# Choice logits as eight more columns, residual in PSUM, 64x64 probability blocks in a two-layer tower

**Profile.** The page is one execution under the profiler, slowest core; times in us unless marked ns, Lnnn a source line. Parts: engine busy times, 40 slices in busy tenths (PEclk is TensorE's granted clock), DMA queues, the critical chain, the costliest instruction groups (busy, mean ns, idle before and its releaser), DMA issues.

```text
span 231.4 us, 4344 instructions
## 1 busy us (share of the span) xinstructions
PE 211.2 (91%) x1533; PEld 159.8 (69%) x1533; DVE 160.9 (70%) x373; ACT 134.0 (58%) x235; POOL 79.5 (34%) x75
## 2 busy tenths in 40 slices
PE   7599899998757999899999999999999889889993
PEld 2257577766656887688888888888887465469973
DVE  4574573588897598978787878787885676594323
ACT  5283456887567556676767676767693242445520
POOL 0004982024246100053526262626244643470000
PEclk9999999999999999999999999999999999999999
DMA  6999405957670000423232414120200000000003
GB/s 175 296 355 303 172 0 112 195 107 148 132 225 0 3 0 3 110 79 80 101 99 86 104 78 107 74 93 0 91 3 0 3 1 0 0 0 3 0 0 91
DMA packets 28065, 19.83 MB, mean 86 GB/s; under 512 B 23696, under 2 KB 25040, under 8 KB 27920
## 3 DMA queue, kind: packets, MB, share of 16 engines
q1 hardware_dynamic: 28048, 19.61, 30.2%
HBM read 15.90 MB, written 3.70 MB: 85 GB/s over the span
## 4 chain that ended last, share of the span: by engine, by line
PE 71%; DVE 14%; DMA 5%; POOL 3%; ACT 2%; issue 2%; SPq 1%; DVEq 0%; ACTq 0%
PE banks L585 17%; PE banks L587 16%; PE banks L586 16%; DMA x_in<-x_cols 3%; PE banks L935 3%; PE banks L696 3%; PE banks L609 2%; DMA rel_sb<-rel_dram 2%; PE banks L593 2%; POOL rstd L282 2%; PE banks L957 2%; DVE xn L1055 1%; PE banks L599 1%; PE banks L747 1%; DVE onehot L1303 1%
## 5 line engine op out<-in xcount | busy, mean ns | idle before, releaser
L478 ACT ACTIVATE banks<-banks,b 128x512 f32<-128x512 f32 x64 | 40.5, 663 | 20.1 <-PE banks L587 17.8
L1152 DVE TENSOR_TENSOR hid_lo<-banks,hid_hi 128x512 fp32r<-128x512 f32 x64 | 40.9, 680 | 0.0
L308 POOL TENSOR_TENSOR w_lo<-raw,w_hi 128x1024 fp32r<-128x1024 f32 x8 | 19.2, 2406 | 42.2 <-ACT w_hi L489 41.6
L1161 DVE CAST hid_hi<-banks 128x512 fp32r<-128x512 f32 x32 | 21.9, 685 | 16.2 <-ACT banks L478 16.2
L585 PE MATMUL banks<-xt_hi,w_hi 128*128 128x512 f32 x64 | 25.9, 404 | 1.0 <-DVE hid_lo L1152 0.9
L599 PE MATMUL banks<-idle 128*128 128x512 bf16 x94 | 25.0, 406 | 1.2 <-DVE idle L992 1.2
L326 POOL TENSOR_TENSOR acc<-acc,scaled 128x512 f32<-128x512 f32 x15 | 19.4, 1290 | 18.3 <-DVE scaled L1207 18.1
L587 PE MATMUL banks<-xt_hi,w_lo 128*128 128x512 f32 x64 | 25.2, 394 | 0.0
L587 PE MATMUL banks<-hid_hi,w_lo 128*128 128x512 f32 x64 | 25.2, 394 | 0.0
L586 PE MATMUL banks<-hid_lo,w_hi 128*128 128x512 f32 x64 | 25.2, 394 | 0.0
L586 PE MATMUL banks<-xt_lo,w_hi 128*128 128x512 f32 x64 | 25.2, 394 | 0.0
(11 more groups left out here) (198 smaller groups left out, 427.1 us busy)
## 6 DMA issues: line engine op xcount, KB each, us to landing
raw<-moe SPq DMA_DIRECT2D x8, 512.0 KB, 4.8
comb_bc<-comb_dram SPq DMA_DIRECT2D x8, 512.0 KB, 4.3
m<-moe SPq DMA_DIRECT2D x1, 2060.0 KB, 8.9
rel_dram<-pos_sb SPq DMA_DIRECT2D x8, 256.0 KB, 3.1
rel_sb<-rel_dram SPq DMA_DIRECT2D x16, 128.0 KB, 3.4
x_in<-x_cols SPq DMA_DIRECT2D x2, 512.0 KB, 6.2
rel_dram<-pads SPq DMA_DIRECT2D x4, 256.0 KB, 7.2
qw<-qkv_w SPq DMA_DIRECT2D x1, 768.0 KB, 9.1
```

Of the source, the lines that this page charges most:

```text
L308: pool.tensor_tensor(w_lo[j][:], raw[j][:], w_hi[j][:].bitcast(F32), ALU.subtract)\
L478: act.activation(bank[ft][:], bank[ft][:], ACT.Silu, bias=b1[j][:, ft:ft + 1]).then_inc(S["silu"], 1)
L1152: dve.tensor_tensor(hid_lo[:, c, ft], bank[ft][:], hid_hi[:, c, ft].bitcast(F32), ALU.subtract)\
L1161: dve.tensor_copy(hid_hi[:, c, 2 * pair + 1], bank[2 * pair + 1][:]).then_inc(S["h_hi"], 1)
```

**Timings so far.**

- time, median of 3 runs: 233.57 us (231.68 to 234.35)
- the profiled execution's own time: 233.91 us
- its span: 231.4 us
- busy: PE, PEld: 211.2 us (91%), 159.8 us (69%)
- busy: DVE, ACT, POOL: 160.9 us (70%), 134.0 us (58%), 79.5 us (34%)
- chain that ended last, by engine: PE 71%, DVE 14%, DMA 5%, POOL 3%, ACT 2%
- mean granted TensorE clock: 0.998

**Reference program.**

```
# h: (16, 64, 128), the output of the first layer
X = layernorm(h)
h = h + softmax(X @ X.T) @ X               # self-attention inside each image, no weights
X = layernorm(h)
S = softmax(X @ Wg)                        # Wg: 128 x 8; the choice logits are X @ Wg
G, I = top_k(S.T, 16)                      # each of 8 experts chooses 16 tokens of an image
h = h + scatter_add(I, G * expert(X[I]))   # 128 -> 256 -> 128 with gelu
```

**Change tried.** Layer normalisation subtracts a mean and multiplies by `rstd`, so the choice logits of a token are `rstd` times the product of the unnormalised token with a `Wg` whose column means are subtracted. The changed kernel appends that centred `Wg` to the identity (`ident_g`, 136 columns): turning the sum then gives, beside the 128 features of a tile, its eight unscaled logits. They go through the first normalisation as columns of `xn_g` and through the attention product; the residual with its eight columns is added in PSUM by a product of the identity with the copy `h2_g`. Two tiles of 136 columns share a PSUM bank. The probabilities are kept as 64 columns a tile, are divided by their sum before they are transposed, and are transposed and multiplied as 64x64 blocks. The second transpose, its copy and the products with `Wg` are gone; the logits are shifted by their maximum and then multiplied by `rstd`. The split of the second layer's weights (`u1_hi`, `u1_lo`) is issued during the first expert instead of behind the last one.

```diff
@@ -36,6 +36,7 @@
 E1, F1 = 8, 256
 CAP = L * 2 // E1
 SLOT = 2 * CAP
+XG = X + E1
 EPS = 1e-5
 E_CAP = float(np.exp(40.0))
 MASKED = -1000.0 * HD ** 0.5
...
@@ -117,7 +118,9 @@
         m1 = sb(ctx, "m1", E1, RAW1)
         idle = sb(ctx, "idle", 512, dt=BF16)
         spare = sb(ctx, "spare", 4)
-        s_prob = sb(ctx, "s_prob", NT, P)
+        s_prob = sb(ctx, "s_prob", NT, L)
+        ones = sb(ctx, "ones", P)
+        ident_g = sb(ctx, "ident_g", XG)
         ident = cst[:, IDENT:IDENT + P]
 
 
...
@@ -167,7 +170,9 @@
 
         with ExitStack() as sec:
             s_shift = sb(sec, "s_shift", NT, L)
-            s_pt = sb(sec, "s_pt", NT, P)
+            s_pt = sb(sec, "s_pt", NT, L)
+            h2_g = sb(sec, "h2_g", NT, XG)
+            xn_g = sb(sec, "xn_g", NT, XG)
             s_row = sb(sec, "s_row", 3, NT)
             x4t = sb(sec, "x4t", NT, P)
             choice = sb(sec, "choice", 4, NT, E1)
...
@@ -184,6 +189,12 @@
             y_g = sb(sec, "y_g", NT, E1, SLOT)
             y_nat = sb(sec, "y_nat", NT, 2, X)
             c_mat = sb(sec, "c_mat", NT, 2, P)
+
+        def tile_in_bank(t):
+            return bank[2 + t // 2][:, t % 2 * XG:(t % 2 + 1) * XG]
+
+        def tiles_in_banks(c):
+            return banks[:, 2 + 2 * c:4 + 2 * c, 0:2 * XG].rearrange("p b (t x) -> p b t x", t=2)
 
         block = ctx.enter_context(nc.Block())
 
...
@@ -297,7 +308,8 @@
                 rstd_of(0, c)
             low_third(1)
             low_third(2)
-            pool.memset(s_prob[:], 0.0).then_inc(S["zeros_made"], 1)
+            pool.memset(ones[:], 1.0 / X).then_inc(S["ones_made"], 1)
+            pool.tensor_copy(ident_g[:, 0:X], ident).then_inc(S["ident_copied"], 1)
 
             pool.wait_ge(S["h_ready"], 2)
             for t in range(NT):
...
@@ -325,6 +337,12 @@
                 pool.wait_ge(S["acc"], 2 + 2 * e + c)
                 pool.tensor_tensor(acc[:, c], acc[:, c], scaled[:, c], ALU.add).then_inc(S["acc"], 1)
 
+            pool.wait_ge(S["u1_hi"], 1)
+            pool.wait_ge(S["router"], 3)
+            for n in range(4):
+                pair = slice(2 * n, 2 * n + 2)
+                pool.tensor_tensor(u1_lo[:, pair], m1[:, pair, 0:F1], u1_hi[:, pair].bitcast(F32), ALU.subtract)\
+                    .then_inc(S["u1_lo"], 1)
             pool.wait_ge(S["acc_start"], 2)
             pool.nop().then_inc(S["acc"], 2)
             with pool.Fori(0, 3) as i:
...
@@ -335,17 +353,9 @@
             for c in range(2):
                 accumulate(6, c)
             accumulate(7, 0)
-            for c in range(2):
-                rstd_of(2, c)
-            pool.wait_ge(S["u1_hi"], 1)
-            for n in range(4):
-                pair = slice(2 * n, 2 * n + 2)
-                if n == 2:
-                    pool.wait_ge(S["self_probs"], 4)
-                pool.tensor_tensor(u1_lo[:, pair], m1[:, pair, 0:F1], u1_hi[:, pair].bitcast(F32), ALU.subtract)\
-                    .then_inc(S["u1_lo"], 1)
-            for c in range(2):
-                rstd_of(3, c)
+            for k in (2, 3):
+                for c in range(2):
+                    rstd_of(k, c)
             for c in range(2):
                 tiles = slice(c * TH, (c + 1) * TH)
                 pool.wait_ge(S["xn_hi"], c + 1)
...
@@ -494,6 +504,8 @@
             for c in range(2):
                 act.wait_ge(S["h1_turned"], c + 1)
                 act.activation(acc[:, c], bank[5 + c][:], ACT.Copy).then_inc(S["acc_start"], 1)
+            act.wait_ge(S["in_moe1"], 16)
+            act.activation(u1_hi[:], m1[:, :, 0:F1], ACT.Copy).then_inc(S["u1_hi"], 1)
             silus(0, 1, 0)
             act.wait_ge(S["router"], 1)
             act.activation(rt[:, 9, 0:NT], rt[:, 8, 0:NT], ACT.Tanh, scale=0.5).then_inc(S["router"], 1)
...
@@ -508,8 +520,6 @@
             silus(7, 1, 1)
 
             act.activation(spare[:, 0:1], mhalf[:, 0:1], ACT.Exp).then_inc(S["table"], 1)
-            act.wait_ge(S["in_moe1"], 16)
-            act.activation(u1_hi[:], m1[:, :, 0:F1], ACT.Copy).then_inc(S["u1_hi"], 1)
 
             def copy_turned(n, b, c):
                 act.wait_ge(S["turned"], n + 1)
...
@@ -518,39 +528,39 @@
 
             for c in range(2):
                 act.wait_ge(S["ln_stats"], 2 * NT + (c + 1) * TH)
-                act.activation(h_a[:, c * TH:(c + 1) * TH].rearrange("p t x -> p (t x)"), bank[4 + c][:], ACT.Copy)\
+                act.activation(h2_g[:, c * TH:(c + 1) * TH].rearrange("p (b t) x -> p b t x", t=2), tiles_in_banks(c), ACT.Copy)\
                     .then_inc(S["h2_ready"], 1)
             for c in range(2):
                 copy_turned(4 + c, 6 + c, c)
-
-            act.wait_ge(S["zeros_made"], 1)
             for c in range(2):
                 tiles = slice(c * TH, (c + 1) * TH)
                 act.wait_ge(S["self_shift"], c + 1)
-                for b2 in range(2):
-                    rows = slice(b2 * L, (b2 + 1) * L)
-                    act.activation(s_prob[rows, tiles, b2 * L:(b2 + 1) * L], s_shift[rows, tiles], ACT.Exp)\
-                        .then_inc(S["self_probs"], 1)
-            for c in range(2):
+                act.activation(s_prob[:, tiles], s_shift[:, tiles], ACT.Exp).then_inc(S["self_probs"], 1)
+            for c in range(2):
+                tiles = slice(c * TH, (c + 1) * TH)
                 act.wait_ge(S["self_turned"], c + 1)
-                act.activation(s_pt[:, c * TH:(c + 1) * TH].rearrange("p t j -> p (t j)"), bank[2 + c][:], ACT.Copy)\
+                act.activation(s_pt[:, tiles].rearrange("p t j -> p (t j)"), bank[c][:, 0:TH * L], ACT.Copy)\
                     .then_inc(S["self_pt"], 1)
-
-
-            for c in range(2):
-                copy_turned(6 + c, c, c)
+            def copy_h3(c):
+                act.activation(h_b[:, c * TH:(c + 1) * TH].rearrange("p (b t) x -> p b t x", t=2),
+                               tiles_in_banks(c)[:, :, :, 0:X], ACT.Copy).then_inc(S["h3_ready"], 1)
+
+            act.wait_ge(S["ln_stats"], 3 * NT + TH)
+            copy_h3(0)
+            act.wait_ge(S["choice_shift"], 1)
+            copy_h3(1)
 
             def high_tokens(c):
                 tiles = slice(c * TH, (c + 1) * TH)
                 act.wait_ge(S["ln_out"], 3 * NT + (c + 1) * TH)
                 act.activation(xn_hi[:, tiles], xn[:, tiles], ACT.Copy).then_inc(S["xn_hi"], 1)
 
-            high_tokens(0)
             act.wait_ge(S["choice"], 1)
             act.activation(choice[:, 1], choice[:, 0], ACT.Exp).then_inc(S["choice"], 1)
-            high_tokens(1)
+            high_tokens(0)
             act.wait_ge(S["choice_turned"], 1)
             act.activation(st[0:NT * E1, 0], bank[3][0:NT * E1, 0:P], ACT.Copy).then_inc(S["choice_t"], 1)
+            high_tokens(1)
             act.activation(spare[:, 1:2], mhalf[:, 0:1], ACT.Gelu).then_inc(S["table"], 1)
             for g in range(4):
                 act.wait_ge(S["gather_full"], g + 1)
...
@@ -801,8 +811,11 @@
                     pe.wait_ge(S["h1_ready"], NT)
                     turn(1, 1, 7, xn)
                     turn_h1(1)
+                    pe.wait_ge(S["ones_made"], 1)
+                    mm(bank[4][:, NT * E0:NT * E0 + E1], ones[:], sml[:, WG1:WG1 + E1], start=True, stop=True)\
+                        .then_inc(S["gate_mean_full"], 1)
                     pe.wait_ge(S["h_lo"], 1)
-                    keep_busy(5, 0)
+                    keep_busy(4, 0)
                     pe.wait_ge(S["xt_lo"], 4)
                 w = slice(t * P, (t + 1) * P)
                 last = three(bank[4][:, t * E0:(t + 1) * E0], xt_hi[:, w], xt_lo[:, w], wg_hi[:], wg_lo[:])
...
@@ -830,17 +843,19 @@
             def tile_of(src, t):
                 return src[:, t // TH, t % TH * P:(t % TH + 1) * P]
 
-            pe.wait_ge(S["acc"], 2 + 2 * (E0 - 1))
-            for t in range(TH, NT):
-                mm(bank[5][:, t % TH * P:(t % TH + 1) * P], tile_of(acc, t), ident, start=t == TH, stop=False)
+            def turn_sum(src, c, first=True, last=True):
+
+                for t in range(c * TH, (c + 1) * TH):
+                    done = mm(tile_in_bank(t), tile_of(src, t), ident_g[:], start=first and t % 2 == 0, stop=last and t % 2 == 1)
+                return done
+
+            pe.wait_ge(S["gate_centered"], 1)
+            pe.wait_ge(S["ident_copied"], 1)
             pe.wait_ge(S["acc"], 2 + 2 * (E0 - 1) + 1)
-            for t in range(TH):
-                last = pe.transpose(bank[4][:, t * P:(t + 1) * P], tile_of(acc, t), ident)
-            last.then_inc(S["acc_turned"], 1)
+            turn_sum(acc, 0).then_inc(S["acc_turned"], 1)
+            turn_sum(acc, 1, last=False)
             pe.wait_ge(S["y_scaled"], 2 + 2 * E0)
-            for t in range(TH, NT):
-                last = mm(bank[5][:, t % TH * P:(t % TH + 1) * P], tile_of(scaled, t), ident, start=False, stop=t == NT - 1)
-            last.then_inc(S["acc_turned"], 1)
```

(134 more changed lines are left out.)

**Forecast.** The chain of short steps between the first expert layer and the transposed choice bounds: 4.9 us saved less 1.7 lost is 3.2, less about 0.4 for hand-overs, 2.8; 233.57 - 2.8 = 230.8 us, range 229.3 to 233.0.

**Outcome.** Change in run time: -1.3%.

The changed kernel takes 230.36 us as a median (229.94 to 231.68) against 233.58 before, a ratio of 0.987 with a 95% interval of 0.983 to 0.991. In a second session it took 231.22 us against 234.04, a ratio of 0.990 (0.985 to 0.994). The profiled execution of the first session has a span of 229.8 us and a time of 231.68, the longest of its four; that of the second has a span of 228.5. Both are shown, because they differ at one place that matters. Some kernels also have a slower state in single executions, and all medians here are of the fast executions alone.

The account below looks back on a forecast made before the run.

Parts of the forecast that it names:

- the short chain between the two expert layers: From the first expert layer's last product to the transposed choice probabilities: only this chain of short steps can pay.
- 1.7 us forecast as lost: Ahead of attention's output: first half ready near 190.0 instead of 188.3 us, from more columns, residual products and earlier-summed probabilities.
- The over-priced term: Residual products between scores and transposes in attention: about 0.95 us a half, at the rate of the 128-column products.
- The bet that the 64x64 products overlap in pairs: Attention's 64x64 products overlap in pairs as the score products do; if they don't, another 1.5 us goes.
- 5.8 us forecast for 10.73: From first attention tiles to the choice's transpose: about 4.9 us less than 10.73, so some 5.8 us.
- The list of what goes and what comes: Same chain: additions (1.13 + 1.01) and about 3.7 go; multiplication about 0.25, then about 0.5 and 0.35 come.
- The named danger: Granted clock falls with fewer idle products and longer waits: 7.6 us more, about 238.4 us; slower given 0.07.
- free at both places: Weight split of 1.91 us moves into idle ScalarE time in the first expert, costs nothing; in a shadow before too.
- 0.4 us for hand-overs: About 0.4 us taken off the net gain of 3.2 us for hand-overs, leaving 2.8 us.

**Why the prediction was right, and where its sum was not.**

**The outcome and its main cause.** The change makes the kernel 1.0 to 1.3% faster: 230.36 us against 233.58, and 231.22 against 234.04 in a second session. The forecast was 230.8 us. What the change saves lies between the moment when attention's output is ready and the transposition of the choice probabilities: 10.73 us before, 6.50 after. The main cause is that the second transposition and the choice products, on the way from attention's output to the choice, are replaced by eight columns carried along. With this part alone undone the transposed choice came 2.78 us later and the kernel took 233.09 us, where the kernel before took 233.81 beside it. The second cause is the residual in PSUM: with the addition alone put back on VectorE that chain was 1.43 us longer. The two add up to 4.21 of the 4.23 us. From the gain goes a costlier front (1.15 us, below), so that with the logits undone little is left: the stretch up to the one-hot matrices of the choice is then 0.28 us shorter than before. With the addition put back the kernel took 233.32 us, more than 1.43 us would make; in its trace the granted clock fell ahead of attention's output (0.94 us later) and again behind the choice (0.77 us against the trace of the changed kernel without a fall). The 64x64 blocks and the probabilities divided before they are turned were not undone by themselves.

**Where the change acts.** The forecast said that only the short chain between the two expert layers can pay. That is right: this stretch, from the first product that turns the sum of the first expert layer to the first one-hot matrix of the choice, went from 27.18 us to 24.54 in one trace of the changed kernel and 25.31 in another; everything behind it has the same length within 0.02 us, and the first expert layer within 0.2.

**Ahead of attention's output: 1.7 us forecast as lost, 1.15 measured.** The sign was right, the size was 0.5 too large, and of the reasons one was over-priced. That the probabilities are now summed and multiplied by VectorE before they are turned is what shows. Their first exponentials start 0.9 us earlier than before (8.47 us behind the first turning product against 9.39), because TensorE now makes the first half's scores ahead of the second half's transposition, and yet the first half is turned 1.27 us later (11.56 against 10.29). The first of these lines is of the kernel before, the second of the changed one:

```profile
185.57 0.66 PE L868 MATMUL banks<-cst,s_prob 128*128 128x128 f32 x4 [0.71 <-ACT s_prob L532]
...
187.10 0.68 PE L893 MATMUL banks<-cst,s_prob 64*64 64x64 f32 x16 [0.48 <-DVE s_prob L1268]
```

The over-priced term is the residual products, about 0.95 us a half in the forecast. They last that long (1.08 and 1.18 us), but mostly in waits of TensorE: with the residual products missing, the first scores started only 0.16 us earlier. What the second half's cost was not seen, as the clock fell in that trace.

The bet that the 64x64 products overlap in pairs holds. The timeline of the changed kernel has them beside full products of the same 136 columns:

```profile
175.54 2.02 PE L849 MATMUL banks<-ident_g,acc 128*128 128x136 f32 x16
...
188.62 2.02 PE L901 MATMUL banks<-xn_g,s_pt 64*64 64x136 f32 x32
```

Twice as many records, each of the same 0.28 us, take the same 2.02 us. The Trainium skill, page "TensorE: Matmul & The Clock Gate", Part 3, says that matmuls which use different parts of the array run concurrently; this pair of lines agrees.

**From attention's output to the transposed choice: 5.8 us forecast for 10.73, 6.50 measured.** This is the step that missed. The list of what goes and what comes left out one term. The 128x64 multiplication that makes the choice probabilities took 1.19 us and not 0.23, because it started 0.15 us behind a GpSimd subtraction and lasted until that ended. With GpSimd's two subtractions issued later it took 0.22 us, this part of the chain was 5.53 us, 0.3 less than forecast, and the kernel took 229.14 us. Before, the same pair of instructions met in the other order and cost VectorE nothing:

```profile
198.79 0.23 DVE L1277 TENSOR_TENSOR choice<-choice,crow 128x64 f32<-128x64 f32 x1
198.86 1.28 POOL L352 TENSOR_TENSOR xn_lo<-xn,xn_hi 128x512 fp32r<-128x512 f32 x1 [0.67 <-ACT xn_hi L546]
```

VectorE came first there by 0.07 us. The Trainium skill, page "SBUF — State Buffer", section "Who interferes with whom", says that the two engines share a pair of SBUF ports, that a VectorE instruction with two SBUF inputs contends with a GpSimd one that reads SBUF, and that the later of the two waits for the whole of the earlier. In the changed kernel this agrees with the trace: the multiplication started at 195.01 us inside GpSimd's subtraction (194.86 to 196.12) and ended at 196.20. In the lines above VectorE's 0.23 us agrees too, but that GpSimd waited does not show: its 1.28 us is within the 1.26 to 1.29 that it takes elsewhere.

**Behind the transposed choice: nothing forecast, 0.4 to 1.2 us lost.** From the transposed choice to the one-hot matrices it was 3.39 us before, 4.59 in one trace of the changed kernel and 3.83 in the other. In both a 64x128 comparison took 0.63 or 0.65 us instead of 0.22, held by GpSimd's second subtraction in the same way. In the trace with 4.59 the granted clock fell as well, as the busy time and clock by stretches show (stretch and its length, PE busy, PEclk, DMA share, GB/s):

```profile
194.00:196.00 2.00, 0.20 (x1) 1.00 0.00 0
196.00:198.00 2.00, 1.74 (x6) 0.72 0.00 0
198.00:200.00 2.00, 2.00 (x6) 0.50 0.00 0
200.00:202.00 2.00, 2.00 (x10) 0.93 0.00 0
```

TensorE stood idle for 2.06 us, with the clock at 1.00, and then worked at 0.50, the lower of its levels, 1.2 GHz against 2.4. What made this cost time was not real work but eleven idle products: they took 4.22 us instead of 2.54, and the small transposition of the slots (the places of the chosen tokens) stood behind them in program order. That is 0.76 us, the difference of the two traces.

**The named danger.** The forecast gave the fall of the clock as the strongest way to slower, for fewer idle products and longer waits, at 7.6 us. It came in one of two traces of the changed kernel, and at a tenth of that price: by 202 us it was back at 1.00, ahead of the second layer's expert products, whose stretch is unchanged.

**The moved weight split.** The split of the second layer's weights into a high and a low part was called free at both places by the forecast. At the new place, during the first expert, it is: that layer is longer by 0.2 us at most, and as long (93.08 us against 93.05 and 93.07) with the split taken away from it. At the old place no multiplication with both operands in SBUF stood beside it before, but now two would: with the split alone put back, the new multiplications of the probabilities took 1.15 and 0.74 us instead of 0.42, and the kernel took 232.46 us, 1.2 more than the changed kernel beside it. So the move protects almost half of the gain, which the forecast didn't see; in the one trace of it the clock fell too, so not all of the 1.2 us need be the multiplications.

**Why the number still fitted.** The forecast gain was 2.8 us; where the clock stayed up, the trace has 2.64. Three terms were too pessimistic: 0.4 us for hand-overs, of which no trace shows any, 0.5 us in the front, and 0.3 us in the chain without the held multiplication. Against them stand the 1.0 and 0.4 us in which VectorE was held. Errors of more than a microsecond cancelled, and that the gain came within 0.2 us of the forecast is in part luck.

**Open.** Whether 2 us of idle TensorE lower the clock differs from one execution of the same kernel to the next; nothing here tells what decides it. Nor is it known how much of this the change brings: executions of the kernel before also have mean granted clocks down to 0.978, without a trace that shows where. About 0.3 us of the difference of the medians in the second session lies outside the span and is not explained, and in the first the medians are 0.6 us further apart than the better of the two traces.

**What to carry to other kernels.**

A linear step behind a normalisation can be computed ahead of it on centred weights and carried as a few more columns; what that saves is the whole chain of transposition, copy and product, here 2.8 us for eight columns. When a change shortens a chain, look at which GpSimd instructions now lie across VectorE instructions with all their operands in SBUF: a start 0.15 us behind GpSimd's made 1 us, and two waits on GpSimd took another 1.3 us off the total (229.14 us, against 230.46 in the same session for the changed kernel with more idle products). Idle products issued to keep TensorE busy had better end before the real product behind them is ready even at half the clock: eleven of them fitted at 2.54 us and not at 4.22. Fewer were not tried.

**What was not expected of the hardware.**

- A VectorE instruction of 0.22 us that starts behind a GpSimd subtraction lasts until that ends, and the trace counts the wait as busy time: 1.19 and 0.63 us in the changed kernel, 0.22 and 0.22 with GpSimd moved. It holds for a comparison with one input in SBUF (the 0.63) as well as for a multiplication with two. The search for the eight largest of 64 (0.34 us), a reduction (0.41) and a reciprocal (0.18) beside GpSimd kept their usual length.
- The granted clock fell to 0.50 behind 2.06 us without a product in one execution and stayed at 1.00 in another of the same kernel with the same gap.
- In two of the altered kernels the clock also fell in the attention part: to 0.50 behind 0.69 us without a product where the residual products were missing, and to 0.58 (mean of two microseconds) where the weight split stood at its old place and the probabilities came late. That the missing products caused the first of these falls was not shown.
